# Head attention: positions as the moving operand, head sums transposed back on TensorE

**Trace summary.** How to read it: one execution, slowest core, us unless ns; L and a number is a source line. 1 busy time by engine, 2 the same in 40 slices (tenths; PEclk the granted TensorE clock), 3 DMA queues, 4 the chain that set the end, 5 groups by cost and what they waited for, 6 DMA issues and landing times. The chain is left out here.

```text
span 2099.1 us, 42551 instructions
## 1 busy us (share of the span) xinstructions
PE 1775.0 (85%) x17707; PEld 1303.7 (62%) x17707; DVE 1701.5 (81%) x4148; ACT 1069.6 (51%) x1163; POOL 218.9 (10%) x235
## 2 busy tenths in 40 slices
PE   2699999995899974399989998999899759999750
PEld 2466666665688864277767776777677546666430
DVE  6888889985999958788998999888989860676658
ACT  5433334323211115688878887888788434432100
POOL 0000000000000000000000000000000014377750
PEclk8799999995899997699999999999999959999875
DMA  4666667721000000500030003000000020000111
GB/s 85 150 147 146 159 150 167 170 79 41 11 22 22 12 7 3 180 32 22 22 101 22 22 22 101 22 32 22 21 22 22 1 73 5 4 7 6 7 4 41
DMA packets 63054, 114.54 MB, mean 55 GB/s; under 512 B 16459, under 2 KB 41107, under 8 KB 56598
## 3 DMA queue, kind: packets, MB, share of 16 engines
q0 software_dynamic: 10752, 35.14, 10.5%
q1 hardware_dynamic: 49814, 60.00, 8.9%
q10 hardware_dynamic: 2304, 16.78, 1.9%
HBM read 119.59 MB, written 25.85 MB: 69 GB/s over the span
## 5 line engine op out<-in xcount | busy, mean ns | idle before, releaser
L1198 ACT ACTIVATE ha_pos_act<-ha_p,t_steep_c 128x1024 fp8e4<-128x1024 f32 x608 | 670.9, 1143 | 119.0 <-PE bank L1328 115.9
L1328 PEld LDWEIGHTS bank<-t_VH,ha_pos_act 128*128 128x128 fp8e4 x4864 | 282.7, 98 | 167.0 <-DVE ha_pos_act L1221 69.5
L1328 PE MATMUL bank<-t_VH,ha_pos_act 128*128 128x102 bf16 x4864 | 322.1, 209 | 63.4 <-DVE ha_pos_act L1221 63.4
L1314 PE MATMUL bank<-t_VH,ha_adjT 128*128 128x408 bf16 x1024 | 363.1, 355 | 0.0
L1314 PE MATMUL bank<-t_VX,ha_adjT 128*128 128x408 bf16 x1024 | 344.9, 337 | 0.0
L667 PE MATMUL bank<-t_V,da_pos 128*128 128x387 bf16 x1024 | 336.7, 329 | 5.0 <-DVE da_neg L495 5.0
L667 PE MATMUL bank<-t_V,da_neg 128*128 128x387 bf16 x1024 | 337.9, 330 | 0.0
L1210 DVE TENSOR_SCALAR ha_pos_dve<-ha_p,t_neg_c 128x1024 fp8e4<-128x1024 f32 x416 | 311.5, 749 | 4.8 <-DMA ha_p<-p_rows 4.8
L1221 DVE TENSOR_TENSOR ha_pos_act<-ha_pos_act,ha_adjT 128x256 int32<-128x256 int32 x608 | 253.4, 421 | 2.4 <-DMA ha_adjT<-adjT_dram 2.4
L1328 PEld LDWEIGHTS bank<-t_VH,ha_pos_dve 128*128 128x128 fp8e4 x3328 | 189.8, 97 | 86.6 <-DVE ha_pos_dve L1221 27.5
L1328 PE MATMUL bank<-t_VH,ha_pos_dve 128*128 128x102 bf16 x3328 | 219.6, 209 | 19.7 <-DVE ha_pos_dve L1221 19.7
(11 more groups left out here) (300 smaller groups left out, 2400.1 us busy)
## 6 DMA issues: line engine op xcount, KB each, us to landing
t_rows<-in_adj POOLq DMA_DIRECT2D x32, 1024.0 KB, 10.9
adjT_dram<-da_adjT ACTq DMA_DIRECT2D x16, 1024.0 KB, 11.4
ha_p<-p_rows SPq DMA_DIRECT2D x32, 512.0 KB, 3.6
ha_adjT<-adjT_dram SPq DMA_DIRECT2D x64, 256.0 KB, 6.5
digits_dram<-da_digits SPq DMA_DIRECT2D x8, 512.0 KB, 4.1
ffn_digits<-digits_dram SPq DMA_DIRECT2D x8, 512.0 KB, 4.3
x_tiles<-in_x SPq DMA_DIRECT2D x4, 512.0 KB, 6.3
da_srow<-s_row SPq DMA_DIRECT2D x16, 128.0 KB, 9.7
```

What stands on the lines that cost most here:

```text
L1198: act.activation(slot[:].rearrange("p a b -> p (a b)"), prow[h % 2][:], ACT.Sigmoid, bias=tab["steep_c"][:, j, h:h + 1], scale=STEEP, satu ...
L1314: last = pe.matmul(kit.bank[4 + k][:, 0:PARTS * H * G1], adjT[q % 2][:, i // 2, j, (i % 2) * P:(i % 2 + 1) * P], cols, start=(j == 0), sto ...
L1328: last = pe.matmul(kit.bank[2 * (h % 2) + i // JT][:, i % JT * HCOLS:(i % JT + 1) * HCOLS], slot[:, i // 2, (i % 2) * P:(i % 2 + 1) * P], ...
```

**Old kernel.**

- time, median of 3 runs: 2104.74 us (2100.9 to 2107.61)
- time of the profiled execution: 2100.9 us
- its span: 2099.1 us
- mean granted TensorE clock: 0.917
- TensorE (PE) busy: 1775.0 us (85%)
- TensorE weight loads (PEld) busy: 1303.7 us (62%)
- VectorE (DVE) busy: 1701.5 us (81%)
- ScalarE (ACT) busy: 1069.6 us (51%)
- GpSimd (POOL) busy: 218.9 us (10%)

**Task.**

```python
def _L1_gnn_ref(x, W, b, a, adj_matrix):          # N = 4096 nodes, 8 heads of 16 features
    node_feats = (x @ W.T + b).reshape(num_nodes, num_heads, half)
    logit_parent = (node_feats * a[None, :, :half]).sum(axis=-1)
    logit_child = (node_feats * a[None, :, half:]).sum(axis=-1)
    attn_logits = logit_parent[:, None, :] + logit_child[None, :, :]
    attn_logits = jax.nn.leaky_relu(attn_logits, 0.2)
    attn_logits = jnp.where(jnp.abs(adj_matrix)[..., None] != 0.0, attn_logits, 0.0)
    attn_probs = jax.nn.softmax(attn_logits, axis=1)
    out = jnp.einsum('ijh,jhc->ihc', attn_probs, node_feats)
    return out.reshape(num_nodes, -1)
...
x = x + _L1_gnn_ref(_layernorm(x, axis=-1), L1_gnn_W, L1_gnn_b, L1_gnn_a, adj)
```

**Change tried.** The head sums are computed with the operands exchanged: the table is stationary (128 columns of `VH`, of which 102 are the head's own and the rest the next head's, or zeros after the last one), and the positions are moving, 512 columns at a time. The result lies with table columns on partitions and nodes i along the bank. ScalarE copies it to SBUF (`head`), TensorE transposes it back in eight blocks into banks 6 and 7, and VectorE reduces those as before. The copy, the transposes and the reduction of a head take place at tiles 12, 18 and 24 of the next one, and `finish` still begins at tile 24. The ring of positions made by VectorE has 4 buffers instead of 8.

```diff
--- before.py
+++ after.py
@@ -1094,6 +1094,7 @@
                                                op1=ALU.subtract))
                 s.did(dve.tensor_scalar(tab["neg_c"][:], c_col, -1.0, None, ALU.mult))
                 s.did(dve.tensor_scalar(tab["steep_c"][:], c_col, STEEP, None, ALU.mult))
+                s.did(dve.memset(tab["VH_run"][:, T * H * PARTS * 2 * G1:], 0.0))
                 dve.wait_ge(products, 2 + n_g + 1)
                 s.did(dve.tensor_copy(tab["S"][:].rearrange("p h c -> p (h c)"), kit.bank[2][:, 0:H * G1]))
                 ready = tab["hv_ready"]
@@ -1127,30 +1128,32 @@
     CH, QUARTER = 8 * P, 2 * P
     IT, PIECES = CH // P, CH // QUARTER
     CHUNKS = N // CH
+    HALF = CH // 2
     BY_DVE = (1, 3, 6, 8, 10, 13, 15, 17, 20, 22, 24, 27, 29)
     BY_ACT = tuple(j for j in range(T) if j not in BY_DVE)
-    RING_ACT, RING_DVE = 8, 8
+    RING_ACT, RING_DVE = 8, 4
     LOADS = 4
     LT = T // LOADS
     EDGES_FROM = 3
 
-    MOVE_AT, EDGES_MOVED_AT = 20, EDGES_FROM - 1
-    assert IT == H and 0 in BY_ACT and T - 1 in BY_ACT
+    MOVE_AT, EDGES_MOVED_AT, JOIN_AT, JOINED_AT = 12, EDGES_FROM - 1, 18, 24
+    assert IT == H and 0 in BY_ACT and T - 1 in BY_ACT and MOVE_AT in BY_ACT
     assert len(BY_ACT) * H % RING_ACT == 0 and len(BY_DVE) * H % RING_DVE == 0
     HCOLS, UC = PARTS * 2 * G1, 2 * G1
     JT = IT // 2
     adjT_in = [[kit.sem(f"adjT_in{b}_{i}") for i in range(LOADS)] for b in range(2)]
     p_in = [kit.sem(f"p_in{i}") for i in range(2)]
-    compared, by_dve, pos_made, act_used, dve_used, head_moved, edges_done, edges_moved, fin = (
-        kit.sem("ha_" + n) for n in ("compared", "by_dve", "pos_made", "act_used", "dve_used", "head_moved", "edges_done",
-                                     "edges_moved", "fin"))
-    FIN, FINISH_FROM = 10, 24
+    compared, by_dve, pos_made, act_used, dve_used, head_moved, joined, join_moved, edges_done, edges_moved, fin = (
+        kit.sem("ha_" + n) for n in ("compared", "by_dve", "pos_made", "act_used", "dve_used", "head_moved", "joined",
+                                     "join_moved", "edges_done", "edges_moved", "fin"))
+    FIN, FINISH_FROM = 10, JOINED_AT
     with ExitStack() as own:
         sb = lambda n, s, d=F32: own.enter_context(nc.sbuf_tensor("ha_" + n, s, d))
         adjT = [sb(f"adjT{b}", [P, PIECES, T, QUARTER], F8) for b in range(2)]
         pos_act = [sb(f"pos_act{i}", [P, PIECES, QUARTER], F8) for i in range(RING_ACT)]
         pos_dve = [sb(f"pos_dve{i}", [P, PIECES, QUARTER], F8) for i in range(RING_DVE)]
         prow = [sb(f"p{i}", [P, CH]) for i in range(2)]
+        head = sb("head", [HCOLS, CH])
         U = sb("U", [P, IT, H, UC])
         GX, GD = sb("GX", [P, IT, H, G1]), sb("GD", [P, IT, H, G1])
         rden = sb("rden", [P, IT * H, 1])
@@ -1188,6 +1191,13 @@
 
             @block.scalar
             def _(act):
+                def move_head(n, h):
+                    act.wait_ge(act_used, len(BY_ACT) * (n + 1))
+                    wait_past(act, joined, n)
+                    for i in range(2):
+                        act.copy(head[:, i * HALF:(i + 1) * HALF], kit.bank[2 * (h % 2) + i][0:HCOLS, :]
+                                 ).then_inc(head_moved, 1)
+
                 def chunk(q):
                     for h in range(H):
                         act.wait_ge(p_in[h % 2], 16 * (H // 2 * q + h // 2 + 1))
@@ -1198,9 +1208,12 @@
                             act.activation(slot[:].rearrange("p a b -> p (a b)"), prow[h % 2][:], ACT.Sigmoid,
                                            bias=tab["steep_c"][:, j, h:h + 1], scale=STEEP, saturate=False
                                            ).then_inc(compared, 1)
+                            if j == MOVE_AT and (h > 0 or q > 0):
+                                move_head(H * q + h - 1, (h - 1) % 2)
 
                 for q in range(CHUNKS):
                     chunk(q)
+                move_head(H * CHUNKS - 1, 1)
 
             @block.vector
             def _(dve):
@@ -1221,12 +1234,12 @@
                     dve.tensor_tensor(slot[:].bitcast(I32), slot[:].bitcast(I32), adjT[q % 2][:, :, j, :].bitcast(I32),
                                       ALU.bitwise_and).then_inc(pos_made, 1)
 
-                def move_head(n, h):
-                    dve.wait_ge(act_used, len(BY_ACT) * (n + 1))
+                def move_join(n, h):
+                    dve.wait_ge(joined, n + 1)
                     for b in range(IT // JT):
-                        last = dve.tensor_reduce(U[:, JT * b:JT * (b + 1), h, :], kit.bank[2 * (h % 2) + b][:, 0:JT * HCOLS]
+                        last = dve.tensor_reduce(U[:, JT * b:JT * (b + 1), h, :], kit.bank[6 + b][:, 0:JT * HCOLS]
                                                  .rearrange("p (i k c) -> p i c k", i=JT, k=PARTS), AX.X, ALU.add)
-                    last.then_inc(head_moved, 1)
+                    last.then_inc(join_moved, 1)
 
                 def move_edges(n, i):
                     dve.wait_ge(edges_done, LOADS * (n + 1))
@@ -1243,7 +1256,7 @@
                                       .to_broadcast([P, IT * H, G1]))
                     U1, U2, GXp, GDp = pairs(U)[:, :, 0:G1], pairs(U)[:, :, G1:UC], pairs(GX), pairs(GD)
                     if n == 0:
-                        dve.wait_ge(head_moved, H * q + H)
+                        dve.wait_ge(join_moved, H * q + H)
                         dve.wait_ge(edges_moved, IT * q + IT)
                         dve.tensor_tensor(U1, U1, coef("A"), ALU.mult).then_inc(fin, 1)
                     elif n == 1:
@@ -1286,8 +1299,8 @@
                             if h > 0 or q > 0:
                                 if j == EDGES_MOVED_AT:
                                     move_edges(IT * q + h - 1, (h - 1) % IT)
-                                if j == MOVE_AT:
-                                    move_head(H * q + h - 1, (h - 1) % H)
+                                if j == JOINED_AT:
+                                    move_join(H * q + h - 1, (h - 1) % H)
                             if q > 0 and h == 0 and j >= FINISH_FROM:
                                 finish(q - 1, j - FINISH_FROM)
                             if q > 0 and h == 1 and j < FIN - (T - FINISH_FROM):
@@ -1296,13 +1309,22 @@
                 for q in range(CHUNKS):
                     chunk(q)
                 move_edges(IT * CHUNKS - 1, IT - 1)
-                move_head(H * CHUNKS - 1, H - 1)
+                move_join(H * CHUNKS - 1, H - 1)
                 for n in range(FIN):
                     finish(CHUNKS - 1, n)
                 dve.wait_ge(fin, FIN * CHUNKS)
 
             @block.tensor
             def _(pe):
+                def join(n):
+
+                    pe.wait_ge(head_moved, 2 * (n + 1))
+                    wait_past(pe, join_moved, n)
+                    for i in range(IT):
+                        last = pe.transpose(kit.bank[6 + i // JT][:, i % JT * HCOLS:(i % JT + 1) * HCOLS],
+                                            head[:, i * P:(i + 1) * P], kit.ident[0:HCOLS, 0:HCOLS])
+                    last.then_inc(joined, 1)
+
                 def edges(q, i, tiles):
 
                     for j in tiles:
@@ -1320,22 +1342,25 @@
                 def chunk(q):
                     for h in range(H):
                         n = H * q + h
-                        wait_past(pe, head_moved, n - 1)
+                        wait_past(pe, head_moved, 2 * (n - 1))
                         for j in range(T):
                             slot, used, _ = place(h, j)
                             pe.wait_ge(pos_made, n * T + j + 1)
-                            for i in range(IT):
-                                last = pe.matmul(kit.bank[2 * (h % 2) + i // JT][:, i % JT * HCOLS:(i % JT + 1) * HCOLS],
-                                                 slot[:, i // 2, (i % 2) * P:(i % 2 + 1) * P], tab["VH"][:, j, h, :, :],
-                                                 start=(j == 0 and i % JT == 0), stop=(j == T - 1),
-                                                 skip_group_check=True)
+                            for i in range(2):
+                                last = pe.matmul(kit.bank[2 * (h % 2) + i][:],
+                                                 tab["VH_run"][:, (j * H + h) * HCOLS:(j * H + h) * HCOLS + P],
+                                                 slot[:, 2 * i:2 * i + 2, :].rearrange("p a b -> p (a b)"),
+                                                 start=(j == 0), stop=(j == T - 1))
                             last.then_inc(used, 1)
                             if j >= EDGES_FROM:
                                 span = T - EDGES_FROM
                                 edges(q, h, range(T * (j - EDGES_FROM) // span, T * (j + 1 - EDGES_FROM) // span))
+                            if j == JOIN_AT and (h > 0 or q > 0):
+                                join(n - 1)
 
                 for q in range(CHUNKS):
                     chunk(q)
```

(5 more changed lines are left out.)

**After the run.** Slower: a run takes 4.0% more time than it did.

| | before | after |
|---|---|---|
| time, median | 2105.73 us (4 runs) | 2189.09 us (4 runs, 2182.51 to 2192.54) |
| ratio | | 1.0396, 95% interval 1.0365 to 1.0426 |
| profiled execution: time, span | 2100.9, 2099.1 us | 2181.31, 2179.5 us |
| mean granted TensorE clock | 0.917 | 0.921 |
| TensorE instructions | 17707 | 11819 |

The kernel became slower by 83.4 us, 4.0%. The predicted 2175 us (2145 to 2203) holds it, 14 us low.

The account below looks back on a forecast made before the run. The prediction took TensorE to bound steady head attention. Its terms, 48 + 29 - 10 + 3 = +70 us on 2104.7, gave 2175 us, range 2145 to 2203.

Parts of the forecast that it names:

- The bound: In steady head attention TensorE limits, busy 49.18 of 50 us; VectorE is busy 45.37 and ScalarE 44.44.
- The new cost of a tile: Head matmuls of one tile after the change: 1024 moving columns at the edge matmuls' pace, about 0.43 us.
- the old one: Eight head matmuls of one tile before the change: 0.38 us, making the change 0.047 us more, +48 us over 1024 tiles.
- The transposes: Eight added to TensorE's queue in each of 32 heads, about 0.9 us a head: +29 us.
- idle time at the chunks' ends: After a chunk's end VectorE bounds, so part of TensorE's extra work fills its idle time: perhaps 10 us in all.
- the ring of 4 buffers: After a chunk's end it shortens VectorE's lead and may return some of the 10 us; no separate size given.
- The end of the stage: The last head ends later by its copy and transposes, about 3 us.
- The rival, fp8 as moving operand at twice the rate: Head matmuls take about 0.22 us a tile, VectorE bounds near 0.66, time ends near 2065 us; faster given 0.05.

**Why the prediction was right, and which term was mis-sized.**

**The main cause.** TensorE bounded head attention before the change, and the change makes it move 1024 columns for every tile instead of 816, two times 512 in place of eight times 102. The head matmuls of a tile went from 0.36 to 0.43 us. A steady head became 2.77 us longer, from 23.71 to 26.48: 2.07 by these matmuls, which is 66 us over the 32 heads, and 0.70 by the new transposes. The proof is the kernel before with its head matmuls widened from 102 to 128 columns, the table padded for them, and nothing else of the change: it took 2181.3 us against 2105.5, ratio 1.0379. The counterpart, the changed kernel moving 408 of every 512 columns, fell from 2189.1 to 2115.2 us. That the first ratio comes so near the 1.0396 of the change itself is in part chance: the change adds 22 us of transposes, but its two long matmuls take 0.430 us where the eight widened ones take 0.446, which saves 16 us over 1024 tiles.

**The bound was read rightly.** The prediction took TensorE as the limit where it is busy 49.18 of 50 us, with slack left on ScalarE for the new copies and on VectorE. After the change VectorE is busy 42.04 and ScalarE 41.31 us of 50, where it was 45.37 and 44.44 before, with the new copies included. One wait it did not see: once in each steady head, before the fourth tile, TensorE waited 0.42 us for VectorE's positions, and 0.20 after the change, so 0.2 us a head, 7 us in all, of the extra matmul time was absorbed there.

**The new cost of a tile was right, the old one too high.** The prediction put two matmuls of 512 columns at 0.43 us, at the edge matmuls' pace of 408 columns in 0.17 us, and the trace shows 0.43. For the eight old ones it used 0.38 us, the tile's 0.72 us less 0.34 for the two edge matmuls. But the edge matmuls hold 0.36: the second one starts 0.19 us before the head matmul behind it. In the trace of the kernel before, a tile's head matmuls start at 1180.39 us and the next edge matmul at 1180.75, which gives 0.36. The eight weight loads therefore cost 2 to 3 ns each beside the 42.5 ns of 102 columns at 2.4 GHz, not the 4 ns that the prediction read. So the difference was called +48 us and was +66. This is the term that was mis-sized most.

**The transposes: called +29 us, in fact +22.** It scaled four earlier ones, 0.44 us for 128 columns each, to 0.9 us for eight. They hold 0.70 us, 88 ns each: they move 102 columns, and 0.44 / 4 x 102 / 128 is just that. With all transposes done twice a steady head grew by 0.70 us once more, from 26.48 to 27.18.

**What is given back in idle time at the chunks' ends: called -10 us, in fact -7, and -1 in the first head.** The heads around a chunk's end are longer than steady ones, as VectorE finishes the chunk there. At the first end the excess was 11.0 us before and 7.1 after; over the three ends it was 31.1 before and 23.9 after, by the starts of the first edge matmul of each head. The very first head took 1.3 us over a steady one before; after, it took exactly a steady one less the transposes that it does not have. So the mechanism was right, but it does not go further: with all transposes done twice the three ends cost 25.9 us, and nothing more was given back; why is open. The prediction's fear that the ring of 4 buffers would return some of it finds no support in the old kernel, where that ring alone took 2105.7 against 2105.5 us, ratio 1.0001; in the changed kernel it was not tested by itself.

**The end of the stage: called +3 us, in fact +0.4.** Most of the last copy and transposes runs while VectorE waits for and reduces the last edge sums: from the last edge matmul to the start of the last step of `finish` it was 12.98 us and is 13.36.

The sum by measured terms up to the last edge matmul is 66.2 + 21.7 (31 heads' transposes) - 7.2 - 1.4 = 79.3 us, and 79.2 us is what the stage grew by. The matmuls were called 18 us too low, the transposes 7 and the end of the stage 3 us too high, and the idle time gave back 2 us less than called: a net 10 of the 14 us by which the prediction was low. That it was not further off owes something to these errors going in opposite directions. The remaining 4 us are the median before, 2105.7 and not 2104.7, and the difference between the medians (+83.4) and the two profiled spans (+80.4), which is within the 10 us over which the runs of the changed kernel spread.

**The rival, fp8 as moving operand at twice the rate, did not happen.** The prediction gave it a tile of 0.66 us, bound by VectorE, and 2065 us in all; 0.06 us less for 1024 tiles would be 61 us less, 2044, and what brings this to 2065 was not worked out. Two fp8 matmuls of 512 columns take 0.43 us, 2.38 columns a nanosecond; two of 408 take 0.34, the same. Each is the pace of the bf16 edge matmuls, 408 in 0.17 us, with TensorE at a granted clock of 1.00, 2.4 GHz: about one column a cycle. The Trainium skill, "TensorE: Matmul & The Clock Gate", section "Weight-path perf modes — Fast Weight Load (FWL) and DoubleRow", says that fp8 without DoubleRow runs at bf16 speed; the trace agrees. The same page of the Trainium skill, section "Back-to-back issue gap", gives N/2.4 + 2.5 ns between single matmuls at the full clock, by which an estimate is 45 ns at 102 columns and 216 at 512; the trace has 0.36/8 = 45 and 0.43/2 = 215 ns. The sustained 131 ns that the same section gives for N=512 is not what this kernel shows, and the measurement decides.

**What to carry to other kernels.**

Where TensorE bounds, count the columns that pass through it: which operand moves decides that. Columns of the stationary tile that hold nothing useful are not in this count, but they are waste: with 816 columns moved, a tile's head matmuls took 0.36 us with all 128 stationary columns of use, and 0.34 in the changed kernel cut to 408 of every 512 moved columns, with 102 of use. With the positions stationary 102 columns moved for each 128 nodes; exchanged, 26 of 128 stationary columns were waste, and the moved columns rose by 128/102. Fewer and longer instructions, or less busy weight loads, gain little while the loads hide behind the matmuls: the changed kernel cut to the same 816 columns took 23.26 us a head without its transposes, against 23.71 before, and 23.96 with them. And a burst's cost is read from the start of its first matmul to the start of the next group, not from durations or by subtracting a rounded neighbour.

**What the runs showed of the hardware that was not expected.**

- Eight pairs of weight load and matmul of 102 columns are nearly as cheap as two of 408: 0.36 against 0.34 us for 816 columns, about 3 ns for each of the six pairs saved. In the stage the weight loads' busy time fell from 573 to 417 us, and the time did not follow.
- An f32 transpose on TensorE took 88 ns at 102 moved columns (0.70 / 8) and 110 at 128 (0.44 / 4), 0.86 ns a column both times, about twice the 0.42 ns of the bf16 and fp8 matmuls; the granted clock was 1.00 in all these places. The two transposes also differ in their partitions, 102 and 128, so that the columns decide is likely and not shown.
- In the old kernel half of VectorE's ring of buffers could be taken away at no cost (ratio 1.0001); the other ring, of 8 buffers for 19 of 32 tiles, was left as it was.
- TensorE busy 49.18 of 50 us was still not free of waits: once a head it stood 0.42 us for positions from VectorE, and of the 71 ns by which a tile's matmuls grew (359 to 430) only 65 reached the time of a head.
